# Second feed-forward and linear attention of a decoder: one half finished early, the next layer taken half by half

**Trace summary.** How to read it: one execution, slowest core, us unless ns; L and a number is a source line. 1 busy time by engine, 2 the same in 40 slices (tenths; PEclk the granted TensorE clock), 3 DMA queues, 4 the chain that set the end, 5 groups by cost and what they waited for, 6 DMA issues and landing times. The chain is left out here.

```text
span 5114.2 us, 63506 instructions
## 1 busy us (share of the span) xinstructions
PE 4349.8 (85%) x23432; PEld 2336.0 (46%) x23432; DVE 2662.4 (52%) x5937; ACT 1868.7 (37%) x3296; POOL 989.0 (19%) x1124
## 2 busy tenths in 40 slices
PE   6798889889679888988967988898896898889888
PEld 3454444643344444464334444446434454444643
DVE  6556343744655634374465563437446555343744
ACT  3243222436324322243632432225363243222536
POOL 2121110313212211032321211103232121100322
PEclk8898899979789889998978989999897898999989
DMA  2000100000100010000010001000001000100000
GB/s 81 1 3 27 59 6 0 3 18 1 57 1 3 27 59 6 0 3 18 1 57 1 3 27 59 6 0 3 18 2 55 1 3 27 59 6 3 1 18 4
DMA packets 20912, 93.11 MB, mean 18 GB/s; under 512 B 5228, under 2 KB 14444, under 8 KB 17796
## 3 DMA queue, kind: packets, MB, share of 16 engines
q1 hardware_dynamic: 20580, 88.80, 4.6%
HBM read 86.70 MB, written 2.10 MB: 17 GB/s over the span
## 5 line engine op out<-in xcount | busy, mean ns | idle before, releaser
L217 POOL TENSOR_SCALAR rstd_e<-mean_var 128x4 f32<-128x4 f32 x120 | 27.3, 227 | 2413.6 <-DVE mean_var L183 2413.2
L2196 DVE TENSOR_TENSOR arena<-ps,arena 128x512 f32<-128x512 f32 x256 | 176.4, 690 | 466.7 <-ACT arena L2146 466.7
L2146 ACT ACTIVATE arena<-ps 128x512 f32<-128x512 f32 x288 | 171.9, 597 | 605.8 <-PE ps L2094 605.7
L1641 ACT ACTIVATE arena<-ps 77x512 f32<-77x512 f32 x384 | 196.1, 590 | 420.8 <-PE ps L1559 420.8
L2093 PE MATMUL ps<-xT,w_even 128*128 128x512 f32 x576 | 307.9, 617 | 3.1 <-DVE arena L2183 3.1
L2548 PE MATMUL ps<-w_even,w_odd 128*128 128x512 f32 x640 | 304.2, 619 | 2.8 <-issue 2.8
L2100 PE MATMUL ps<-arena,w_even 128*128 128x512 f32 x576 | 295.0, 594 | 6.9 <-DVE arena L2196 4.7
L766 PE MATMUL ps<-xT,w_even 128*128 128x512 f32 (+1 forms) x544 | 269.7, 619 | 0.4
L2094 PE MATMUL ps<-arena,w_even 128*128 128x512 f32 x512 | 265.0, 599 | 0.0
L206 DVE TENSOR_TENSOR y_tok<-ps,x_tok 128x512 f32<-128x512 f32 x72 | 49.4, 686 | 343.1 <-PE ps L704 265.1
L1832 PE MATMUL ps<-arena,w_odd 128*128 128x512 f32 x512 | 220.4, 592 | 0.0
(11 more groups left out here) (440 smaller groups left out, 9340.6 us busy)
## 6 DMA issues: line engine op xcount, KB each, us to landing
w_even<-in_w SPq DMA_DIRECT2D x4, 6916.0 KB, 19.1
w_even<-in_w SPq DMA_DIRECT2D x4, 3313.5 KB, 10.9
w_odd<-in_w SPq DMA_DIRECT2D x4, 2824.5 KB, 9.6
w_odd<-in_w SPq DMA_DIRECT2D x4, 2095.0 KB, 8.5
w_odd<-in_w SPq DMA_DIRECT2D x4, 2048.0 KB, 15.2
x_in<-in_x SPq DMA_DIRECT2D x10, 256.0 KB, 2.9
w_odd<-in_w SPq DMA_DIRECT2D x4, 577.0 KB, 3.3
result<-x_tok SPq DMA_DIRECT2D x8, 256.0 KB, 2.3
```

Of the source, the lines that this page charges most:

```text
L1641: nc.scalar.activation(m["PT"][j % 2][:, c, :], bank(2 + c)[0:KC, :], ACT.Exp, scale=scale)\
L2146: nc.scalar.activation(e_sg[i % 2], bank(i % 2), ACT.Silu).then_inc(e_silu.sem, 1)
L2196: j = nc.vector.tensor_tensor(e_h[i % 2], bank(2 + i % 2), e_sg[i % 2], ALU.mult)
```

**Starting point.**

| what | value |
|---|---|
| median of 3 runs | 5138.06 us (5127.23 to 5144.56) |
| profiled execution: own time, span | 5115.77 us, 5114.2 us |
| busy, share of the span | PE 85%, DVE 52%, PEld 46%, ACT 37%, POOL 19% |
| mean granted TensorE clock | 0.902 of full speed |
| transfers | 93.11 MB, 18 GB/s over the span |

**Computes.**

```python
x = _layernorm(x + _L0_attn_ref(x, ...), axis=-1)
...
x = _layernorm(x + _L1_ffn_ref(x, w1_w, w1_s, w2_w, w2_s, h1_w, h1_s, h2_w, h2_s, w3_w, w3_s), axis=-1)
x = _layernorm(x + _L2_attn_ref(x, Wq, bq, Wk, bk, Wv, bv, Wp, bp), axis=-1)
x = _layernorm(x + _L2_xattn_ref(x, ctx_1024, ctx_1024, mask_SxS2_fk1, Wq, ...), axis=-1)
...
```

**Patch.** The diff leaves the computation as it is and changes order, in both sublayers and on all four engines.

- L1F on TensorE: after the first group of half 1's second hidden product comes the w3 product of half 0, after the second group the turning of its result, after the fourth the turning of half 0's normalised state, then the w3 product of half 1, the drain with `layer_done`, L2A's projection of half 0 (`pe_l2a_project`), and the turning of half 1's result.
- ScalarE copies half 0's w3 product after that group's GELU, and its turned state before half 1's w3 product.
- VectorE normalises half 0 in L1F, but makes only sum and moments of half 1; its normalise comes in L2A, behind the biases and minima of half 0 (`parts(0)`).
- GpSimd adds L2A's output bias to half 0 before half 1's reciprocal root.
- L2A goes half by half, and the context products of L2X go one at a time between its stages, into banks 2 and 5 (`pe_context_product`); ScalarE copies a half's context keys before that half's heads (`act_context_copies`). VectorE makes the columns for the mask before `parts(1)`.

```diff
+            for g, c in GC:
+                hidden(0, g, c)
+            for c in range(4):
+                hidden(1, 0, c)
+            hidden(1, 1, 0)
+            result(0)
+            hidden(1, 1, 1)
+            pe_turn_result(pe, L1F, 0, g_copied, g_sT)
+            hidden(1, 1, 2)
+            hidden(1, 1, 3)
+            pe_turn_state(pe, L1F, 0)
+            result(1)
             nc.tensor.drain().then_inc(layer_done.sem, 1)
+            pe_l2a_project(pe, 0)
+            pe_turn_result(pe, L1F, 1, g_copied, g_sT)
...
                     nc.scalar.activation(dst[g][:, c, :], bank(4 + c % 2), ACT.Gelu, scale=W(L1F, w + "s")[:, c:c + 1])\
                         .then_inc(g_gelu.sem, 1)
-            for g in G:
-                act.wait_ge(g_acc.sem, g_acc[g])
-                nc.scalar.activation(g_sT[g], bank(6 + g), ACT.Identity, scale=W(L1F, "w3s")).then_inc(g_copied.sem, 1)
+                    if (s, g, c) == (1, 1, 0):
+                        result(0)
+            act_copy_state(act, L1F, 0, xT[0][:, :])
+            result(1)
...
-            for g in G:
-                dve_norm(dve, L1F, g)
+            dve_norm(dve, L1F, 0)
+            dve_sum(dve, L1F, 1)
...
-            for g in G:
-                pool_rstd(pool, L1F, g)
+            pool_rstd(pool, L1F, 0)
+            pool.wait_ge(*w_loaded(L2A))
+            pool_add_bias(pool, L2A, L1F, 0, W(L2A, "bo"))
+            pool_rstd(pool, L1F, 1)
...
+            pe_turn_state(pe, L1F, 1)
+            pe_l2a_project(pe, 1)
+            products(0)
+            pe_context_product(pe, L2X, "k", 0, 2)
+            heads(0)
+            products(1)
+            pe_context_product(pe, L2X, "k", 1, 5)
+            result(0)
+            heads(1)
+            pe_context_product(pe, L2X, "v", 0, 2)
+            pe_context_product(pe, L2X, "v", 1, 5)
+            result(1)
             nc.tensor.drain().then_inc(layer_done.sem, 1)
...
+            exps(0)
+            act_copy_state(act, L1F, 1, xT[1][:, :])
+            exps(1)
+            act_context_copies(act, L2X, "k", 0, 2)
+            heads(0)
+            act_context_copies(act, L2X, "k", 1, 5)
+            heads(1)
+            act_context_copies(act, L2X, "v", 0, 2)
+            act_context_copies(act, L2X, "v", 1, 5)
...
+            dve.wait_ge(*w_loaded(L2A))
+            parts(0)
+            dve_normalise(dve, L1F, 1, x_tok[1])
+            features(0)
             dve_context_columns(dve, L2X)
+            parts(1)
+            blocks(0)
+            features(1)
+            blocks(1)
             dve_norm(dve, L2A, 0)
             dve_sum(dve, L2A, 1)
 
         def pool_l2a(pool):
             pool_context_zero(pool, L2X)
-            for g in G:
-                pool_add_bias(pool, L2A, L1F, g, W(L2A, "bo"))
+            pool_add_bias(pool, L2A, L1F, 1, W(L2A, "bo"))
             for g in G:
                 pool_rstd(pool, L2A, g)
```

**After the run.** The edit saved 0.56% of the run time.

The changed kernel took 5099.59 us (median of 5 runs, 5093.88 to 5128.27) beside 5140.61 us for the kernel before (5 runs, 5127.23 to 5149.15): ratio 0.9944, 95% interval [0.9918, 0.9969]. In a second comparison it gave 5108.33 us (12 runs) against 5136.09 (35 runs), 0.9960 [0.9935, 0.9985]. Both intervals exclude 1, so it is faster, by 0.4 to 0.6%: by the ratios 20 to 30 us where 11.7 was forecast. The profiled execution of the changed kernel took 5121.69 us, longer than that of before (5115.77): a single profile can't show a gain of this size, but it shows where the pieces went.

What follows compares the result with a forecast made beforehand. Bound: a relay of waits between engines from the last hidden products to the next layer's first scores. Scores at t = 55.5 against 58.4, 2.9 us a step, 11.7 in four: 5138.06 to 5126.4 us; range 5108 to 5143.

Steps and rivals of the forecast that it cites:

- Order up to half 1's state: L1F: early half brings forward only its own work; sums at t = 10.9 and 25.8, half 1 ready at 34.0.
- The lock: GpSimd's clearing of `m3` and `v` holds VectorE's last `parts(0)` operation and half 1's normalise; 2.2 us a step.
- The cold start: TensorE idles 8.3 us before half 1's turn, so turn to end of Wkv runs at half clock: 6.6 us.
- The key copies' 1.7 us: ScalarE's five key copies come before half 0's heads in L2A and cost the chain of waits 1.7 us.
- The relay's sum: Chain of waits between engines, hidden products to next layer's first scores: t = 55.5 against 58.4, 2.9 us a step.
- From the relay to the whole: Whole kernel: 2.9 us a step gives 11.7 in four, 5102.5 on the profiled span, 5126.4 on the median.
- bigger gain: Rival: half 1's work escapes the clearing (2.2 us a step) or TensorE regains full clock (2.4); 20 to 30 us; chance 0.30.

Runs made afterwards that it cites:

- The early half alone: Kernel before with L1F in the new order and half 0's projection at its end, attention stage by stage as before; 5138.13 us, ratio 1.0018.
- before with two more products: Kernel before with two unread products more a step between L1F's first and second hidden products; 5130.95 us, ratio 0.9987.
- the kernel with the warm gap: Changed kernel with eight unread products in TensorE's idle time ahead of half 1's turn; 5126.66 us, ratio 0.9998.
- early clearing: Changed kernel with GpSimd clearing `m3` and `v` ahead of its wait for half 1's moments, and seven unread products before half 1's turn; 5101.04 us, 0.9980.
- late clearing with warming: Changed kernel with GpSimd's clearing behind half 1's bias addition and seven unread products before half 1's turn; 5107.45 us, ratio 0.9947.
- its repeat: The changed kernel run again without edit, 12 runs; 5108.33 us, ratio 0.9960.
- the late clearing: Changed kernel with GpSimd clearing `m3` and `v` after half 1's bias addition instead of ahead of it; 5117.92 us, ratio 0.9976.
- with filler: Four unread products at the start of each cross attention, in both kernels: changed 5113.62 us, ratio 1.0005; before 5159.98 us, 1.0099.

**Why the prediction was right in its sign and wrong in its size.**

**Order up to half 1's state:** right. The sums came within 0.1 us, half 1 at 34.1. The early half alone gained nothing, as argued; it lost about 1 us a step at the scores.

**The lock:** right in mechanism and price. A min and the normalise are the held pieces; taking the clearing away gives 2.4 us. The Trainium skill, "SBUF — State Buffer", Who interferes with whom, says of a VectorE operation in a two-port mode and a GpSimd instruction that the first to issue blocks the other for its whole length; the rows agree with such a block (1.48 us for 0.43), though none tells the mode. The operation that reads the accumulators took its usual 1.22 us at 1865.52, with the clearing beginning at 1866.21.

**The cold start:** right, and a little larger than taken. 7.2 us against 6.6 (6.8 in step 1); warmed, 4.2.

**The key copies' 1.7 us:** wrong. TensorE comes to `result(0)` when the copy ends (1883.33 and 1883.27), so the copies are hidden; the step named one member of the relay and overlooked that `products(1)` and a key product stand in TensorE's queue ahead of `result(0)`. It left the sum nearly as it was, since the other member is as late.

**The relay's sum:** mis-sized by 1.0 us. Forecast 2.9 us a step at the scores, measured 1.9 (58.4 to 56.5): 0.6 from the cold start, 0.3 from sum to scores (8.5 for 8.22).

**From the relay to the whole:** this step failed. "In four" and "on the profiled span" took every later layer as unchanged. L2X gave back 1.4 us a step in the profile, with 13.7 us at half clock near its start where most steps before have 10.2. The other layers go with the granted clock: at equal clock the change is worth 4.5 us, and 16 of the 20.5 us in the second comparison are clock in layers with the same instructions. So the forecast's time lies on the high side of what was measured, and the outcome fell by luck to the numbers of the rival "bigger gain" (5108 to 5118; the first median, 5099.59, is lower still) without either of its mechanisms: half 1's work did not escape the clearing, and TensorE was not back at full clock.

**What stays open.** Why the changed kernel fell into patterns with less half clock, and whether its order brings them. It needs no shorter relay: before with two more products had 0.9001 on the same chip as well. Nor does a shorter relay always bring it: the kernel with the warm gap saved more in its stretch and gained nothing, early clearing brought home little over a quarter of its saving. Nor is before fixed: its medians are 5134.7, 5136.1 and 5107.2 us on three chips, and its line against the clock reads 5120.1, 5120.0 and 5119.4 at 0.900 on them. In the experiments on the first and the third of these chips the changed kernel as it stands wasn't run, so whether it beats before there is open.

**What to carry to other kernels.**

Follow a moved piece to the end of its stretch, and then ask what the granted clock does in the layers behind it; where runs of one program differ by more than the forecast gain, compare them against the clock as well, or what the clock does in other layers is taken for the edit's worth; where the edit changes the clock in its own stretch, keep that apart. When a wait is removed, look at once for the next member and fill both gaps together: late clearing with warming brought the scores to between 53.3 and 53.9, early clearing with warming to 50.8. A queue's order decides who is late: put a piece of a slow engine where the engine that it locks is waiting anyway.

**What the runs showed of the hardware that was not expected.**

One program, one chip: 5094.84 to 5148.85 us in 29 runs, and nearly all of it goes with the mean granted clock (0.892 to 0.907; correlation -0.99). 0.01 of clock is 102 us at half clock, and by the lines of before on the three chips it costs 37.0 to 39.5 us, 0.36 to 0.39 us for each. The Trainium skill, "TensorE: Matmul & The Clock Gate", Terms, puts the penalty at the slowed time times one less the granted share, which at half clock gives an estimate of 0.50 for each; here it is less. Part of the slowed time is idle: from 1861.72 to 1870.74 in step 2 of the changed kernel TensorE works 0.60 us, and the mean clock of that stretch is 0.82. That other engines' work covers a further part is likely, not shown.

Whole steps tend to settle on few lengths: 1266.3, 1269.8, 1273.2, 1276.2 and 1280.0 us hold, within 0.5 us, all nine profiled steps 2 to 4 of before, the changed kernel and its repeat, and the kernel with the warm gap has 1280.0 in all of steps 2 to 4. Not every step fits: 1283.8 us stand in the early half alone, 1286.7 with the late clearing, 1261.9 to 1300.6 with filler. A saving of a few microseconds in one layer can vanish in the next one.
